# GpSimd's output stores in another order: each piece of the output behind its own sum, in two chained attention blocks

### What does this kernel compute?

```python
# block 0
h = group_norm(x, gn_w, gn_b)
q, k, v = conv1x1(h, wq, bq), conv1x1(h, wk, bk), conv1x1(h, wv, bv)
w = softmax(einsum('bcq,bck->bqk', q, k) / 16)
x = x + conv1x1(einsum('bqk,bck->bcq', w, v), wo, bo)
# block 1
att = einsum('bcn,bdn->bcd', x, x)
feat_e = einsum('bcd,bdn->bcn', softmax(max(att) - att), x)
out_ch = beta * feat_e + x
fb, fc, fd = conv1x1(x, wb, bb), conv1x1(x, wc, bc), conv1x1(x, wd, bd)
feat_p = einsum('bcm,bnm->bcn', fd, softmax(einsum('bkn,bkm->bnm', fb, fc)))
out = out_ch + alpha * feat_p + x
```

### What was edited?

The list of GpSimd's steps is written anew. The stores of batch 0 stand ahead of `x1l.1.1` and `xnl.3.0`, those of batch 1 around the splits of batches 2 and 3, those of batch 2 behind `x1l.3.0`, with `st.2.1.1 st.2.1.0` behind `st.3.0.0 st.3.0.1`. No other line differs: the 16 stores, their sizes, their waits and every other engine's list stay.

```diff
 POOL_ORDER = """
-    rstd.0 x0n.0.1 x0l.1.1 x0l.1.0 rstd.1 xnl.1.0 xnl.1.1 x1l.0.0 x1l.0.1 xnl.2.0 xnl.2.1 x1l.1.0 x1l.1.1 xnl.3.0
-    xnl.3.1 st.1.0.1 x1l.2.0 st.1.0.0 st.0.0.1 st.0.1.1 x1l.2.1 x1l.3.0 st.1.1.1 st.0.1.0 st.3.0.0 st.3.0.1 st.2.1.1
-    st.3.1.0 st.2.1.0 st.0.0.0 st.2.0.1 st.3.1.1 st.2.0.0 st.1.1.0
+    rstd.0 x0n.0.1 x0l.1.1 x0l.1.0 rstd.1 xnl.1.0 xnl.1.1 x1l.0.0 x1l.0.1 xnl.2.0 xnl.2.1 x1l.1.0 st.0.0.1 st.0.0.0
+    x1l.1.1 st.0.1.0 st.0.1.1 xnl.3.0 xnl.3.1 st.1.0.0 st.1.0.1 x1l.2.0 x1l.2.1 st.1.1.1 st.1.1.0 x1l.3.0 st.2.0.0
+    st.2.0.1 st.3.0.0 st.3.0.1 st.2.1.1 st.2.1.0 st.3.1.0 st.3.1.1
 """.split()
```

### What did one profiled run look like?

How to read it: one execution, slowest core, us unless ns; L and a number is a source line. 1 busy time by engine, 2 the same in 40 slices (tenths; PEclk the granted TensorE clock), 3 DMA queues, 4 the chain that set the end, 5 groups by cost and what they waited for, 6 DMA issues and landing times.

```text
span 397.3 us, 5718 instructions
## 1 busy us (share of the span) xinstructions
PE 386.4 (97%) x2046; PEld 199.5 (50%) x2046; DVE 295.4 (74%) x507; ACT 264.4 (67%) x401; POOL 48.4 (12%) x45
## 2 busy tenths in 40 slices
PE   6799999999999999999999999999999999999996
PEld 3455644446554544445456444454454554555444
DVE  4999997865698888568897867366769986988611
ACT  2626877695789866478788568628667869766700
POOL 1400123012000700020000220402000210000013
PEclk9989999999999999999999999999999999999999
DMA  7800546359128275750664625496543499275855
GB/s 243 303 19 0 107 107 151 62 116 177 26 54 183 57 159 105 160 106 9 152 151 93 155 54 126 121 178 135 77 106 80 92 240 199 54 150 124 180 131 185
DMA packets 159203, 48.93 MB, mean 123 GB/s; under 512 B 155940, under 2 KB 156904, under 8 KB 159176
## 3 DMA queue, kind: packets, MB, share of 16 engines
q1 hardware_dynamic: 157776, 44.51, 51.4%
q0 software_dynamic: 1248, 4.06, 3.0%
q10 hardware_dynamic: 152, 0.00, 0.0%
HBM read 5.58 MB, written 4.19 MB: 25 GB/s over the span
## 4 chain that ended last, share of the span: by engine, by line
PE 82%; DVE 8%; ACT 5%; issue 2%; DMA 2%; POOL 1%; SPq 0%; DVEq 0%; ACTq 0%; POOLq 0%
PE sum_ps L1047 13%; PE sum_ps L1049 13%; PE sum_ps L1048 13%; PE score_ps L1047 11%; PE score_ps L1048 11%; PE score_ps L1049 11%; PE score_ps L1182 3%; PE score_ps L1210 2%; DVE negmax L845 2%; DVE pieces L641 2%; DMA x<-in_L_conv_wk_dram 2%; ACT exps L474 1%; PE score_ps L1196 1%; POOL xn_l L414 1%; ACT pieces L486 1%
## 5 line engine op out<-in xcount | busy, mean ns | idle before, releaser
L641 DVE SCALAR_TENSOR_TENSOR pieces<-exps,recip,pieces 128x1024 f16<-128x1024 f32 x64 | 89.7, 1411 | 6.2 <-ACT pieces L486 5.9
L845 DVE TENSOR_REDUCE negmax<-score_ps 128x1 f32<-128x1024 f32 x64 | 77.8, 1215 | 13.4 <-PE score_ps L1049 6.7
L486 ACT ACTIVATE pieces<-exps,recip 128x1024 f16<-128x1024 f32 x64 | 72.1, 1138 | 18.1 <-DVE recip L853 15.2
L474 ACT ACTIVATE exps<-score_ps,negmax_s,block 128x1024 f32<-128x1024 f32 x32 | 38.3, 1198 | 22.3 <-DVE negmax_s L846 20.9
L474 ACT ACTIVATE exps<-score_ps,negmax_s,scales 128x1024 f32<-128x1024 f32 x32 | 38.4, 1199 | 17.5 <-DVE negmax_s L846 12.7
L1047 PE MATMUL sum_ps<-land,v_h 128*128 128x512 f16 x128 | 48.5, 379 | 0.0
L1047 PE MATMUL score_ps<-xn_h,g_h 128*128 128x512 f16 x128 | 48.5, 379 | 0.0
L1048 PE MATMUL score_ps<-xn_l,g_h 128*128 128x512 f16 x128 | 48.5, 379 | 0.0
L1049 PE MATMUL score_ps<-xn_h,g_l 128*128 128x512 f16 x128 | 48.5, 379 | 0.0
L1049 PE MATMUL sum_ps<-land,v_l 128*128 128x512 f16 x128 | 48.5, 379 | 0.0
L1048 PE MATMUL sum_ps<-land,v_h 128*128 128x512 f16 x128 | 48.5, 379 | 0.0
(11 more groups left out here) (240 smaller groups left out, 683.9 us busy)
## 6 DMA issues: line engine op xcount, KB each, us to landing
x<-in_x_dram SPq DMA_DIRECT2D x8, 512.0 KB, 4.9
out_dram<-x POOLq DMA_DIRECT2D x15, 256.0 KB, 2.9
land<-pieces SPq DMA_TRANSPOSE x64, 3.8
x<-in_L_conv_wk_dram SPq DMA_DIRECT2D x1, 256.0 KB, 6.2
x<-in_L_conv_wq_dram SPq DMA_DIRECT2D x1, 256.0 KB, 6.4
x<-in_L_conv_wo_dram SPq DMA_DIRECT2D x1, 256.0 KB, 7.0
x<-in_L_conv_wv_dram SPq DMA_DIRECT2D x1, 256.0 KB, 7.2
land<-in_L_conv_wd_dram SPq DMA_DIRECT2D x1, 256.0 KB, 5.9
```

The lines of the kernel that those rows point to most:

```text
L474: act.activation(exps[:, n % DEPTH, :], score_ps[s][:, :], ACT.Exp, bias=negmax_s[:, at], scale=unit_of(use), accum_out=rowsum[:, at]).the ...
L486: act.activation(pieces[:, n % DEPTH, 0, :], exps[:, n % DEPTH, :], ACT.Copy, scale=recip[:, n % RING:n % RING + 1]).then_inc(high_piece, 1)
L641: return dve.scalar_tensor_tensor(dst, src, scale, high_part, ALU.mult, ALU.subtract)
L845: link(dve.tensor_reduce(negmax[:, at], ps[:, :], AX.X, ALU.max, negate=True))
```

### How fast was the old version?

| | |
|---|---|
| time, median of 3 runs | 398.52 us (398.35 to 399.6) |
| the profiled execution | 399.08 us, span 397.3 us |
| TensorE busy, granted clock | 97% of the span, 0.996 |
| VectorE, ScalarE, GpSimd busy | 74%, 67%, 12% |
| GpSimd's stores | 16, at 250.7 to 392.8 us, 2.3 to 7.2 us from issue to landing (median 2.9) |
| SyncE's store | issued at 394.0 us, 2.4 us to landing |

### What did the forecast say?

The prediction took TensorE, 97% busy, to bound the kernel where the change acts. From 398.52 us it took 0.3 off at the end and added 0.1 for the middle: 398.3 us, range 397.2 to 399.8.

### Did it help?

New time over old: 0.9959, so close to no change.

The changed kernel takes 397.64 us (median of 20 runs, 396.85 to 399.69); the kernel before, in 20 runs beside it, 399.18 us (397.62 to 400.8). The ratio is 0.9959, 95% interval 0.9948 to 0.9969: faster by 0.41%, some 1.6 us.

A forecast was written before the change was run, and what follows sets the result against it.

The forecast's parts named there:

- TensorE bounds the kernel, and a store counts only at the end or where it disturbs transposes: Middle: TensorE 97% busy, so when a store is issued counts only at the end or where it disturbs transposes feeding TensorE.
- At the end the change wins 0.3 us, at most half a microsecond: End: SyncE's last store, 2.4 us to landing, gains half a microsecond at most without queueing; 0.3 us taken off.
- The four stores near 380 us are free, and the rest of the late ones go to places between 150 and 320 us: Backlog issued between 150 and 320 us; four stores around 380 us drain in nine quiet microseconds, DMA 23% busy.
- In the middle 0.1 us is given back: Middle: eight more 256 KB stores in windows 57 to 62% DMA-busy may delay a transpose under a microsecond; costs 0.1 us.
- TensorE waits 0.9 us between 140 and 380 us: Middle, 140 to 380 us: TensorE waits 0.9 us in all, for VectorE.
- The strongest way to the other side: Middle: several transposes behind stores land late, stopping TensorE 0.5 us in each of four places, giving 400.3 us; slower 0.17.

### Why was the prediction right about the direction, and wrong about the size?

The kernel became faster by 0.41%, 1.6 us, and the cause has two parts. The change takes five late stores of 256 KB out of the end, which shortens it by 0.6 us (3.81 to 3.20 us from the last sum to the end of the span); this is the part that every profile shows. And it takes two stores away from 318 us, where they hold up transposes that TensorE is about to need. With the stores taken away from 318 us and from the cluster near 255 us, and the end left as before, the kernel took 0.15% (0.6 us, interval 0.01% to 0.29%) less than before; the cluster near 255 us is not the reason, as four stores put back there left the changed kernel's time at 0.9964 of before. With the end alone cleared and the two stores left at 318 us it took 0.23% (0.9 us) less. The two make 0.38%, inside the interval of the measured 0.41% (0.31% to 0.52%).

Another comparison points the same way: the five measurements with the end cleared and nothing at 318 us lie at 0.9959 to 0.9967 of before, the one with two stores there at 0.9977. The intervals overlap, so the second part is shown in its direction, above all by six stores put there (404.2 us), and its size is not.

- **TensorE bounds the kernel, and a store counts only at the end or where it disturbs transposes.** This held. With all fourteen earlier stores issued in the nine microseconds behind 380 us the kernel took 0.9965 of before, the same as the changed kernel measured a second time.
- **At the end the change wins 0.3 us, at most half a microsecond.** The mechanism was right and the term was too small by half. I took the quickest landing among GpSimd's stores, 2.3 us, as the floor, but the last store is one of 128 KB issued by SyncE, and with nothing in front of it it landed in 1.9 us. The 0.3 us did not follow from that floor either: from 2.4 to 2.3 us is 0.1. And the late stores in flight were 0.64 MB and not 0.8, as one of GpSimd's last three is of 128 KB. In every profile with a cleared end the end is 3.16 to 3.25 us, in every one with the old end 3.8. Four more stores there made the end 3.3 us longer.
- **The four stores near 380 us are free, and the rest of the late ones go to places between 150 and 320 us.** The first half is right: eight, and even fourteen, cost nothing there. The second missed two stores, which went to 347 us.
- **In the middle 0.1 us is given back, as eight more stores come into windows that are 57 to 62% busy.** This is the step that failed, and it failed in its sign: the middle gave some 0.6 us instead of taking 0.1. I counted the eight stores that come to a new place and not those that leave one: between 140 and 380 us there were six stores before, and there are ten after. The profile before has two stores at 318.08 us, just ahead of the fullest DMA stretch of the middle (1.10, 1.07 and 1.25 of the engines' time in the three windows from 320 to 335 us). In a second profile of the same kernel and in the one with only the end cleared, which has these two stores too, TensorE waited 0.26 and 0.49 us for a transpose near 331 us, and the stretch from block 1's first sum to its last was 0.9 and 0.6 us longer than the 244.2 to 244.3 us of the profiles without a wait for a transpose; none of the seven profiles without stores there has this wait. With six stores there it waited 5.1 us and the kernel took 1.44% more than before.
- **TensorE waits 0.9 us between 140 and 380 us.** True of the execution that I read, and it misled me: that one happened to have no wait near 331 us. The profile of a copy of the same kernel had one. A margin that is used up only in some executions need not show in one profile. The spread of the times does not tell it either: 397.6 to 400.8 us before, 396.9 to 399.7 us after.
- **The strongest way to the other side: the moved stores stop TensorE for 0.5 us in four places.** The mechanism exists, in one place at most. The changed kernel's profile has one such stop, 0.51 us at 352 us behind the two stores at 347 us; a second profile of the changed kernel has none, and with these two stores moved to 380 us the kernel took 0.9967 of before, no better than 0.9959.

A change within 0.3% was called the most likely, with 0.68, and faster by over 0.3% got 0.15; that was too low, since the end was read too small and the middle with the wrong sign. The forecast of 398.3 us for a measured 397.64 looks closer than it was, and this is luck: it started from 398.52 us, the median of three runs, and twenty runs of the same kernel have 399.18. From there the same terms give 399.0 us, and a range moved by the same 0.66 us would begin at 397.9 and miss the measured time. The forecast gain was 0.2 us and the measured one 1.6.

That stores and transposes meet at all, though different engines issue them, is what the Trainium skill states in "DMA: Bandwidth & Descriptors", section "Issuing engines are not separate DMA queues": both run on the same 16 DMA engines and interleave. The traces agree: with six stores issued by GpSimd, one transpose issued by SyncE lands in 12.0 us instead of 4.6.

Two things stay open. The size of the part in the middle is known only to its interval (0.01% to 0.29%); the wait behind it is in two of three profiles and not in the third. And why DMA engines that are full from 256 to 262 us are harmless (1.03 to 1.37 of their time with four stores issued at 254 us) while the same from 320 us on is not was not tried: the traces show that TensorE waits for `land` in the second place and for nothing in the first, not how much room it had.

### What carries over to other kernels?

When a change moves transfers, list the places that they leave as well as those that they enter, and judge each by how full the DMA engines are there and whether the compute engine is about to need a transfer of that moment; in this kernel two stores in the wrong place cost some 0.6 us, six stopped the compute engine for 5.1 us, and fourteen in the right place cost nothing. Keep the last store alone: five stores of 256 KB around it cost 0.6 us, and four more another 2.6 us. And where the bounding engine waits in no row of one profile, take a second profile of the same kernel before calling the stretch free of waits.

### What did the runs show of the hardware?

- A store of 128 KB issued by SyncE with nothing in front of it landed in 1.9 us, with five late stores around it in 2.4 us, with nine in 3.3 us.
- GpSimd's plain stores stretched not only a transpose's way to its landing but also the time that its issue keeps SyncE's queue: 2.04 us with no store near, 4.63 us with two, 6.40 us with six. The next transpose in that queue was issued at 320.93 us without the stores and at 324.01 us with two.
- A pause of TensorE of 5.1 us, up to 334.67 us, was followed by five microseconds at a granted clock of 0.50 (1.2 instead of 2.4 GHz), with 0.88 in the window before, which holds most of the pause, and 0.94 in the one behind; the waits of 0.26 to 0.51 us were followed by none of it (1.00 in every window from 315 to 360 us).
- Some executions lose clock near the start: the profiled one of the kernel before had 0.95 from 10 to 20 us and 0.88 from 20 to 30 us, a mean of 0.996. In the kernel with batch 2's first stores at 380 us, the five of eleven executions whose mean clock was 0.996 had a median of 398.07 us, the six at 1.0 397.56 us.
